# Products of a tile of ones at two places of TensorE's program, between the attention batches and the expert tiles

## What was changed

A helper issues a number of products of the tile of ones with itself, 512 columns each, into bY. TensorE calls it twice: with 14 in step 5 after the last batch, behind a wait for the reading of bY, and with 64 after the last routing step, ahead of the expert tiles. Nothing reads what they write, and no semaphore counts them.

```diff
@@ -416,6 +416,11 @@
+        def idle_products(count):
+
+            for _ in range(count):
+                nc.tensor.matmul(bY[:, :], ones[:, :], ones[:, :].unsqueeze(1).broadcast_to([P, 4, P]), start=True, stop=True)
+
         def tensor_step(pe, b, j):
...
@@ -465,6 +470,9 @@
                     last = nc.tensor.transpose(bO[:, c * P:(c + 1) * P], o[:, jj % 2, c * P:(c + 1) * P], ident)
                 last.then_inc(s["oT_done"], 1)
 
+            if j == 5 and isinstance(b, int) and b == B:
+                wait(pe, "x1_done", B)
+                idle_products(14)
             if j == 7 and has(b - 1):
                 wait(pe, "p0_free", turn(P0, "X2", b, -1))
                 wait(pe, "xn2_done", b * T)
@@ -607,6 +615,7 @@
             pe.wait_ge(s["cx_ready"], 1)
             pe.wait_ge(s["w_lo"], N_LO)
             run_steps(pe, tensor_step, (0, 3))
+            idle_products(64)
             pe.wait_ge(s["wsplit"], 3 * B)
             pe.wait_ge(s["tables"], NTAB)
             run_tiles(pe, tensor_tile)
```

## The program it belongs to

```python
# x (16,256,256), ctx_1024 (16,77,256); 16 heads of 64; 8 experts, hidden 512, top 2
def _L0_xattn_ref(query_sequences, key_sequences, value_sequences, lengths, ...):
    ...
    q = _rope(q); k = _rope(k)
    scores = jnp.einsum('bhqd,bhkd->bhqk', q, k) * (1.0 / np.sqrt(D_Q))
    scores = jnp.where(valid[:, None, None, :], scores, -jnp.inf)
    out = jnp.einsum('bhqk,bhkd->bhqd', jax.nn.softmax(scores, axis=-1), v)
    ...
    return out @ Wo + bo

def _L0_ffn_ref(x, gate_kernel, w0_kernel, w1_kernel, wo_kernel):
    gate_logits = jnp.einsum('ble,en->bln', x, gate_kernel)
    top_k_weights, top_k_indices = jax.lax.top_k(gate_logits, TOP_K)
    softmax_probs = jax.nn.softmax(top_k_weights.astype(jnp.float32), axis=-1)
    ...
    layer_mult = jax.nn.silu(layer_w0) * layer_w1
    intermediate = jnp.einsum('blnh,nhe->blne', layer_mult, wo_kernel)
    return jnp.einsum('blne,bln->ble', intermediate, weights)

x = x + jnp.tanh(g_xattn[0]) * _L0_xattn_ref(_layernorm(x), ctx_1024, ctx_1024, _lenS2, ...)
x = x + jnp.tanh(g_ffn[0]) * _L0_ffn_ref(_layernorm(x), ...)
```

## The kernel as it stood

| | before |
|---|---|
| time, median of 3 runs (lowest to highest) | 952.99 us (949.99 to 953.58) |
| the profiled execution's own time | 951.34 us |
| its span in the profile | 949.4 us |
| TensorE busy, share of the span | 864.8 us, 91% |
| VectorE busy | 661.7 us, 70% |
| GpSimd busy | 632.7 us, 67% |
| ScalarE busy | 593.6 us, 63% |
| TensorE, 615 to 635 us | 1.49 us busy, granted clock 0.50 |

### One profiled run, no edit

The page is one execution under the profiler, slowest core; times in us unless marked ns, Lnnn a source line. Parts: engine busy times, 40 slices in busy tenths (PEclk is TensorE's granted clock), DMA queues, the critical chain, the costliest instruction groups (busy, mean ns, idle before and its releaser), DMA issues. The chain is left out here.

```text
span 949.4 us, 27002 instructions
## 1 busy us (share of the span) xinstructions
PE 864.8 (91%) x8022; PEld 660.0 (70%) x8023; DVE 661.7 (70%) x1751; ACT 593.6 (63%) x1655; POOL 632.7 (67%) x622
## 2 busy tenths in 40 slices
PE   6899998999999999999999998629999999999994
PEld 6678887778778778778778776515666666656653
DVE  4678899898898898998898998634443443444441
ACT  4477877778878878878877876404444444444441
POOL 2646667678678777778768765543666666676654
PEclk9899999999999999999999999859999999999997
DMA  7203222213213222222221221115779778797895
GB/s 234 67 22 79 70 54 65 74 37 86 65 42 85 62 51 75 62 62 64 62 79 47 65 71 29 46 34 101 127 132 123 123 128 126 120 129 128 121 120 73
DMA packets 169467, 79.28 MB, mean 83 GB/s; under 512 B 129674, under 2 KB 162146, under 8 KB 169410
## 3 DMA queue, kind: packets, MB, share of 16 engines
q1 hardware_dynamic: 153730, 59.87, 27.7%
q0 software_dynamic: 15680, 18.69, 13.6%
HBM read 36.57 MB, written 18.29 MB: 58 GB/s over the span
## 5 line engine op out<-in xcount | busy, mean ns | idle before, releaser
L629 ACT ACTIVATE e<-bank,nmx 128x77 f32<-128x77 f32 x512 | 124.0, 326 | 87.8 <-DVE nmx L785 87.1
L1171 POOL DMA_INDIRECT out_dram<-wql,pair x71 | 113.9, 1605 | 65.9 <-issue 50.1
L1131 POOL TENSOR_TENSOR ql<-qp,qh 128x512 bf16<-128x512 f32 x64 | 78.9, 1234 | 70.7 <-ACT qh L666 69.9
L1119 POOL TENSOR_TENSOR qt<-qs,cst 128x512 f32<-128x512 f32 x64 | 83.2, 1300 | 52.9 <-ACT qs L704 41.2
L791 DVE TENSOR_TENSOR pTl<-bank,pTh 77x512 bf16<-77x512 f32 x128 | 86.9, 679 | 25.7 <-ACT pTh L621 25.6
L1159 POOL DMA_INDIRECT wkh<-xn_rows,pair x71 | 73.9, 1041 | 36.6 <-issue 20.1
L621 ACT ACTIVATE pTh<-bank 77x512 f16<-77x512 f32 x128 | 76.2, 595 | 19.6 <-PE bank L443 17.9
L443 PE MATMUL bank<-cst,e 128*77 128x128 f32 x512 | 78.0, 275 | 2.1 <-ACT e L629 2.1
L390 PE MATMUL bank<-woh,oTh 128*128 128x256 f16 x256 | 69.9, 273 | 8.8 <-DVE xres L833 8.5
L390 PE MATMUL bank<-kbd,qh 128*128 128x308 f16 x256 | 76.1, 297 | 2.0 <-DMA kbd<-kst 2.0
L1151 POOL DMA_INDIRECT pair_list<-rec,adr x64 | 65.9, 1029 | 15.9 <-issue 11.2
(11 more groups left out here) (219 smaller groups left out, 3066.0 us busy)
## 6 DMA issues: line engine op xcount, KB each, us to landing
stage<-in_L_ffn_w_kernel_dram SPq DMA_DIRECT2D x32, 256.0 KB
kbd<-kst SPq DMA_DIRECT2D x128, 38.5 KB
xin<-in_x_dram SPq DMA_DIRECT2D x16, 256.0 KB
stage<-in_L_ffn_wo_kernel_dram SPq DMA_DIRECT2D x16, 256.0 KB
xres<-in_x_dram SPq DMA_DIRECT2D x16, 256.0 KB
out_dram<-xres SPq DMA_DIRECT2D x16, 256.0 KB, 2.2
xn_rows<-xn SPq DMA_DIRECT2D x16, 256.0 KB, 2.2
cin<-in_ctx_dram SPq DMA_DIRECT2D x16, 77.0 KB
```

The costliest lines, as they stand in the source:

```text
L629: last = nc.scalar.activation(e[:, j % 2, cols], bS[j % 2][:, cols], ACT.Exp, bias=nmx[:, j % 2, h:h + 1])
L1119: Q.tensor_tensor(qt2[:, :, :], qs[:, ::-1, :], sines, ALU.mult).then_inc(s["qt2_done"], 1)
L1131: Q.tensor_tensor(ql[:, g, :, :], qp[:, :, :], qh[:, g, :, :], ALU.subtract).then_inc(s["q_ready"], 1)
L1171: Q.indirect_dma_start(out, bass.IndirectOffsetOnAxis(pair[:, kk, 0:1], 0), yw[:, kk % 4, :], None, compute_op=ALU.add).then_inc(s[f"scatt ...
```

## On the chip

New time over old: 0.9973, so close to no change.

The kernel with the change takes 949.04 us (median of 22 runs, 946.03 to 952.78), that of before in the same comparison 951.19 us (22 runs, 949.12 to 953.58). The ratio is 0.9973, 95% interval 0.9965 to 0.9981: about 2.6 us faster (0.0027 times 951.19; by the interval 1.8 to 3.3 us, and the two medians lie 2.15 us apart). The profiled execution of after took 949.45 us, its span is 947.5 us.

A forecast was written before the change was run, and what follows sets the result against it. One chain, from the last batch's routing to the first tile's gather, was taken to set the end, with TensorE full afterwards. Gains of 1.4 us and two thirds of about 1.5 summed to about 2.4, giving 950.4 us, range 947.6 to 953.0.

The forecast's parts named there:

- The added products cost nothing, since they fit into idle times of 4.20 and 16.50 us: TensorE's waits before the last transposes and first tile: 14 products take about 2.8 us, 64 take 12.8, at full clock.
- The price of about 0.20 us each: Added products in both waits: cost of one at full clock, taken from 5.00 us for 25 instructions.
- The last transposes and gate products run at full clock, 1.4 us gained on the chain: Last batch's routing: 1.09 and 1.85 us fall to 0.60 and 0.96, gaining 0.49 and 0.89 us.
- The first tile gains two thirds of 1.5 us, as the clock may fall again between its two pairs of transposes: First expert tile: full clock until just before 640 would give about 1.5 us; two thirds counted.
- The discount: First expert tile: only two thirds of about 1.5 us counted, as TensorE pauses between two pairs of transposes.
- the first term: Last batch's transposes and gate products at full clock: 1.4 us gained on the chain.
- the sum of 2.4 us: Whole kernel: 1.4 us from the last batch's routing plus two thirds of about 1.5 us from the first tile.
- From the first tiles on TensorE is full, so a gain ahead of them lasts to the end: Expert tiles: a microsecond gained ahead of the first tiles should last to the kernel's end.
- On the other side: the clock has fallen when the products begin and does not return, 963 us: Both waits: 64 products take 25.6 us, 14 overrun by 1.4; held unlikely, slower by over 0.5% given 0.07.
- 950.4 us: Whole kernel: predicted time, range 947.6 to 953.0; chance 0.77 of staying within 0.5% of before.

## Review

### Why the prediction was right, and where it was not

The main cause of the gain is TensorE's clock. The added products hold it at the upper level (2.4 GHz), or bring it back there, at two places where TensorE waited so long that its granted clock had fallen to 0.50 (1.2 GHz): ahead of the last batch's transposes and gate products, and ahead of the first expert tile. With all 78 products in place but cut to 8 columns each, the ratio was 1.0004 (0.9993 to 1.0015), against 0.9973 (0.9965 to 0.9981) with 512 columns. Each half of the change alone fixed its own place and left the other: with the 14 alone the kernel took 951.42 us, with the 64 alone 951.47, against 952.15 before. In the times of the halves the shares are hardly known, since their intervals (0.9978 to 1.0005 and 0.9976 to 1.0000) are about twice as wide as the gains; the division into two rests on the traces.

- *The added products cost nothing, since they fit into idle times of 4.20 and 16.50 us.* Right. The 14 ended 0.69 us and the 64 ended 0.45 us before the data that TensorE waited for. The price of about 0.20 us each was a little low: the 14 took 3.20 us at the upper level, 0.217 us from start to start.
- *The last transposes and gate products run at full clock, 1.4 us gained on the chain.* Right in kind, a little too large: 1.09 to 0.63 us and 1.85 to 1.03 us, together 1.28; the last batch's first record was issued 1.24 us sooner after the end of the attention work. In the trace of the change 0.84 us of that was left at the first tile, because the records landed later, a step that the forecast left out. With the 14 alone the record came equally soon, and of the gain 0.14 us was left at the third pair of transposes of the expert stage.
- *The first tile gains two thirds of 1.5 us, as the clock may fall again between its two pairs of transposes.* This step missed. The clock stayed at 1.00 from 620 to 640 us, and the whole of it came: from the first pair of transposes to the third 5.12 us passed after the change and 6.61 before, 1.49 gained. The discount was not needed. By luck it made up for the excess in the first term (1.4 us against 0.84), so that the sum of 2.4 us stands beside 2.33 us in the traces and about 2.6 us in the times. The 1.49 us belong to this pair of traces: between the second and the third pair of transposes it was 4.83 us before, and 5.33 and 6.06 us in the two other kernels whose first tile began at the low clock (the 14 alone, and all 78 products at 8 columns).
- *From the first tiles on TensorE is full, so a gain ahead of them lasts to the end.* No single trace shows it: behind the first tiles the expert stage took 274.49 us with the change and 271.98 before, 2.51 us more, where 2.33 had been gained. Only the times show that the gain lasts, by 22 runs on each side.
- *On the other side: the clock has fallen when the products begin and does not return, 963 us.* Half of this happened. The clock did fall in the ranking, within a wait of 1.81 us for VectorE, and the 64 products began at 0.50. But by 620 us, some 5 us after they began, it was back under them. At 0.217 us each they would have taken about 14 us and took 16.58, which the idle time had room for.
- *950.4 us.* Measured 949.04. The sum of 2.4 us from 952.99 gives 950.6; 950.4 stands for a gain of 2.6 us. The forecast was laid on the median of three runs of before, 952.99; with 22 runs that median is 951.19, which is 1.80 us lower and more than accounts for the 1.36 us between forecast and measurement. The forecast's gain, 0.25 to 0.27%, is about the one measured (0.27%, by the interval 0.19 to 0.35%).

The page "TensorE: Matmul & The Clock Gate" of the Trainium skill says in its section on what is actually happening that "the default state is throttled, and activity releases the throttle"; the traces agree, as the clock rises under products that nobody reads, at 512 columns, and not under the same number at 8 columns. The same section says that the number of products at the low clock differs from run to run of one kernel. The traces are in line with it, though each is of another kernel: where the first tile began at the low clock, its stretch from the second to the third pair of transposes took 4.83 us before, 5.33 with the 14 alone and 6.06 with all 78 products at 8 columns, against 3.59 us in both kernels where the 64 wide products stood ahead of it.

### What to carry to other kernels

Where TensorE waits for another engine or a DMA and the work behind the wait lies on the path, look at the granted clock in that stretch: idle time that costs nothing in itself can nearly double the duration of the products that follow it (the last gate products took 1.85 us, and 1.03 with the clock held). Products of 512 columns that nothing reads, put into the wait, held the clock here or brought it back. They must end before the data arrives even when their first part runs at the *low* clock; the margin here was 0.45 us. What fewer products, or products of a width between 8 and 512 columns, would do was not tried. The gain is bounded by the work done at the low clock on the path, here some 2.5 of 950 us (an estimate from the 2.33 us in the traces and the 2.6 us in the times), so it pays only where such stretches are long or many.

### What the runs showed of the hardware that was not expected

- The clock fell without a long single wait. With the change TensorE's waits after the 14 products were 0.69, 0.78 and 1.81 us, with short products between them, and the clock fell within the last of these (0.67 from 613.0 to 613.5 us, 0.50 from there). The fall doesn't come at the same place in each execution: with the 14 alone, where TensorE's program is the same up to there and ran 0.82 us later, the clock was still 1.00 from 614.5 to 615.0 us.
- Two executions differ by more than the change is worth. From the sixth pair of transposes of the expert stage to the last it was 271.98 us before (651.70 to 923.68), 274.49 with the change, 276.81 with the 14 alone, 276.01 with the 64 alone and 272.89 with the products of 8 columns, though the undisturbed pace of 4.12 us a tile gives 267.8 us for these 65 tiles. These pauses make a single trace of the whole kernel useless for a gain of 2 us. Five traces can't tell whether an earlier start makes them longer, and this stays open.
- The loading of the pairs waits for the landing of the last records: from the first of these records' issue 9.24 to 10.15 us passed in the five traces (9.24 before, 10.15 with the products of 8 columns, issued at 617.80 and loaded at 627.95). How much of a gain ahead of it is passed on therefore varies. That the 64 wide products lengthen it is not seen: it was 9.57 us with them alone and 9.83 us without them, with the 14 alone.
